# A quantised FFN behind cross-attention: the down weight prepared in the last attention batch, and the FFN's stages rebuilt

### What is the reference?

```python
# B=8 batches, 224 rows of x, 750 rows of ctx, D=512, INNER=1024 (16 heads of 64), I=1408, QMAX=127
x = x + cross_attention(ctx_1024, layernorm(x), cond)          # softmax over 974 keys
def act_q(x, clip):    # one scale for the whole tensor
    scale = sigmoid(clip) * max(abs(x)) / QMAX
    return clip_(round(x / scale), -QMAX - 1, QMAX) * scale
def weight_q(w):       # one scale for each row of w
    scale = max(abs(w), axis=1) / QMAX
    return clip_(round(w / scale), -QMAX - 1, QMAX) * scale
xq = act_q(layernorm(x), clip_x)
h = act_q(silu(xq @ weight_q(w_gate).T) * (xq @ weight_q(w_up).T), clip_down)
out = x + h @ weight_q(w_down).T
```

### Which lines change?

The attention's weights of Q, K and V lie in one buffer (`w_all`) in the order K, Q, V. In the last batch, from step 11 on, the raw down weight is loaded over the K and Q weights in four parts; VectorE finds the scales, ScalarE rounds and makes it whole. SyncE's transposes of the softmax in the last batch no longer wait for the transpose before on the same semaphore. In the FFN the down weight and the row tiles 4 to 15 are turned by DMA transposes in place of TensorE with a ScalarE copy; there are three PSUM slots for gate and up in place of two; the maxima are taken over 2 to 4 slices at once instead of one; rounding and making whole are divided otherwise between ScalarE and VectorE; the residual is added by VectorE; and matmuls whose results are not used are put on TensorE at the attention's end, at the FFN's start and around the hidden maximum.

```diff
@@ attention, SyncE
                     sp.wait_ge(p_lo_done, 2 * ts + a + 1)
-                    if ts >= LAST_BATCH:
-                        sp.wait_ge(p_turned[a], 16 * ts)
...
+                def load_down():
+                    sp.wait_ge(pj_full, freed(*(u for u in use_of if u[0] in "KQ" and u[1] == B - 1)))
+                    for k in range(C):
+                        sp.dma_start(d_raw[:, k, :], w_down[k * P:(k + 1) * P, :]).then_inc(d_loaded[k], 16)
...
+                    if ts == LAST_BATCH + ROWS_AT:
+                        load_down()
@@ attention, TensorE, at its end
+                for _ in range(30):
+                    nc.tensor.matmul(ob[0:QT, :], o_hi[:, 0, 0:QT], t["wo_hi"][:, 0, :], start=True, stop=True)
                 pe.wait_ge(top_spread, 1)
@@ attention, ScalarE
+                            last = u == ("O", B - 1, PAIRS - 1)
+                            if last:
+                                act.wait_ge(consts, 2)
+                                for k in range(C - 1):
+                                    round_down(k)
                             weighed(*u[1:])
+                            if last:
+                                round_down(C - 1)
+                                for k in range(C):
+                                    whole_down(k)
@@ attention, VectorE
+                            if u == ("O", B - 1, PAIRS - 1):
+                                for k in range(1, C):
+                                    down_scale(k)
                             weighed(*u[1:])
...
+                    if ts == 16 * B - 2:
+                        down_scale(0)
@@ FFN
-D_AT = dict(enumerate((18, 20, 27, 29)))
+HR = 3
+GUR = 3
+ROUND_BY_DVE = (0, 2)
+TOP_SPANS = [(g, i0, i1) for g in range(RG) for i0, i1 in (((0, 4), (4, 8), (8, NI)) if g < RG - 1 else ((0, 4), (4, 8), (8, 10), (10, NI)))]
+WHOLE_BY_DVE = (0, 5, 10, 15)
@@ FFN, SyncE
+                for m in range(TPG, NRT):
+                    sp.wait_ge(S["x_whole_a"], m - TPG + 1)
+                    sp.dma_start_transpose(xq_t[:, :, m * QT:(m + 1) * QT], x_int[q, m % 2, :]).then_inc(S[f"x_turned{m % 2}"], 16)
+                    if m < 2 * TPG:
+                        turn_down(m - TPG)
@@ FFN, GpSimd
-                    nc.gpsimd.tensor_tensor(o_rows[q, n % 2, :], o_rows[q, n % 2, :], x2[q, n, :], ALU.add).then_inc(S["out_ready"], 1)
@@ FFN, TensorE
+                keep_busy(28)
+                for m in range(TPG):
+                    turn_first(m)
...
-                    if n >= 2:
-                        pe.wait_ge(S["h_done"], n - 1)
+                    if n >= GUR:
+                        pe.wait_ge(S["h_done"], n - GUR + 1)
...
-                    for k, u in enumerate(TURNS):
-                        if u[0] == n:
-                            turn(k)
...
+                keep_busy(34)
                 share_top()
+                for _ in range(50):
+                    nc.tensor.matmul(dn[:, 0, 0:P], identb[:], identb[:], start=True, stop=True)
@@ FFN, ScalarE
+                for m in range(1, NRT):
+                    round_hidden(m)
+                    if m > 1 and m - 1 not in WHOLE_BY_DVE:
+                        whole_hidden(m - 1)
@@ FFN, VectorE
-                    if n:
-                        top_of(n - 1)
+                    for k, span in enumerate(TOP_SPANS):
+                        if NI * span[0] + span[2] == n:
+                            top_of(k)
...
-                    dve.wait_ge(S["h_clipped"], m + 1)
-                    nc.vector.tensor_scalar(whole, part, MAGIC, None, ALU.subtract).then_inc(S["h_whole"], 1)
...
+                    dve.wait_ge(S["down_free"], n + 2)
+                    nc.vector.tensor_tensor(o_rows[q, n % 2, :], o_rows[q, n % 2, :], x2[q, n, :], ALU.add).then_inc(S["out_ready"], 1)
```

More of the change, by code:

```diff
@@ L86, with in_order, down_views @@
 WT = 3
+def in_order(region, at, n, parts):
+    return region[:, at:at + n].rearrange("p (c e) -> p c e", c=parts)
+def down_views(t):
+    half = C * I
+    raw = t["w_all"][:, 0:2 * half].bitcast(F32).rearrange("p (r n) -> p r n", r=C)
+    whole = t["w_all"][:, 2 * half:3 * half].bitcast(BF16).rearrange("p (r n) -> p r n", r=C)
+    return raw, whole, t["w_all"][:, 3 * half:4 * half].bitcast(BF16).rearrange("p (i n) -> p i n", i=NI)
 def build(nc, x, ctx_1024, cond, w1, b1, w2, b2, wq, wkv, wo, clip_x, clip_down, w_gate, w_up, w_down, out):
@@ L105, in build @@
             t |= {
-                "wkv_hi": sb("wkv_hi", [P, C, 2 * INNER], F16), "wkv_lo": sb("wkv_lo", [P, C, 2 * INNER], F16),
-                "wq_hi": sb("wq_hi", [P, C, INNER], F16), "wq_lo": sb("wq_lo", [P, C, INNER], F16),
+                **{name: in_order(t["w_all"], k * C * INNER, C * INNER, C)
+                   for k, name in enumerate(("wk_hi", "wk_lo", "wq_hi", "wq_lo", "wv_hi", "wv_lo"))},
                 "wo_hi": sb("wo_hi", [P, PAIRS, D], F16), "wo_lo": sb("wo_lo", [P, PAIRS, D], F16),
@@ L118, in build @@
             prepare_weights(nc, t, done, x, ctx_1024, cond, w1, b1, w2, b2, wq, wkv, wo, clip_x, clip_down)
-            attention(nc, t, done, x, ctx_1024, w_gate, w_up, x2_dram, xn_dram, wgu_dram)
-        feed_forward(nc, t, done, x2_dram, xn_dram, wgu_dram, w_down, out)
+            attention(nc, t, done, x, ctx_1024, w_gate, w_up, w_down, x2_dram, xn_dram, wgu_dram)
+        feed_forward(nc, t, done, x2_dram, xn_dram, wgu_dram, out)
 def load_rows(nc, sp, rows, rows_loaded, x, ctx_1024, b):
@@ L240, in target @@
             kind, g, c = job
+            if kind == "kv":
+                kind, g = "kv"[g // 2], g % 2
             return t[f"w{kind}_{part}"][:, c, g * 512:(g + 1) * 512]
@@ L461, in steps, with attention @@
         yield t, t // 16, t % 16
-def attention(nc, t, done, x, ctx_1024, w_gate, w_up, x2_dram, xn_dram, wgu_dram):
+def attention(nc, t, done, x, ctx_1024, w_gate, w_up, w_down, x2_dram, xn_dram, wgu_dram):
     affine, scales, ident = t["affine"], t["scales"], t["ident"]
@@ L510, in attention @@
         y_top_ready, x_topped, top_spread, tops_shared, far_ready = sem("y_top_ready"), sem("x_topped"), sem("top_spread"), sem("tops_shared"), sem("far_ready")
+        d_loaded = [sem(f"d_loaded{k}") for k in range(C)]
+        d_inv_ready, d_rounded, d_whole = sem("d_inv_ready"), sem("d_rounded"), done["d_whole"]
         use_of, hi_of = {}, {}
@@ L528, in buffer_before, with turned_at @@
             return ts - 2
+        def turned_at(ts, a):
+            if ts < LAST_BATCH:
+                return p_turned[a], 16 * (ts + 1)
+            if spare(ts):
+                return spare_turned[a], 16 * ((ts - LAST_BATCH) // 2 + 1)
+            return p_turned[a], 16 * (LAST_BATCH + (ts - LAST_BATCH) // 2 + 1)
         def parts_of(ts):
@@ L742, in weigh @@
                     for a in range(2):
-                        pe.wait_ge(p_turned[a], 16 * (2 * pair + 2))
+                        pe.wait_ge(*turned_at(2 * pair + 1, a))
+                        if b == B - 1:
+                            pe.wait_ge(*turned_at(2 * pair, a))
                     pe.wait_ge(pj_free, freed(*(("V", b, i, p // 2) for i in range(NKT // 2))))
@@ L754, in weigh @@
                     ins.then_inc(pv_done, 1)
[L756 removed]
+                pe.wait_ge(consts, 2)
                 pe.wait_ge(cleared, 1)
@@ L813, in high_part @@
                     if before is not None:
-                        act.wait_ge(p_turned[a], 16 * (before + 1))
+                        act.wait_ge(*turned_at(before, a))
                     nc.scalar.activation(parts_of(ts)[0:QT, a, 0, 0:KEYS], probs_of(ts)[0:QT, a, :], ACT.Copy,
@@ L1082, in slice_of, with turned_rows, whole_tile @@
             return hidden[:, TPG * g:TPG * (g + 1), i, :]
+        def turned_rows(m):
+            if m < TPG:
+                return S["turned"], m + 1
+            return S[f"x_turned{m % 2}"], 16 * ((m - TPG) // 2 + 1)
+        def whole_tile(m):
+            own = [k for k in range(m + 1) if (k in WHOLE_BY_DVE) == (m in WHOLE_BY_DVE)]
+            return S["h_whole_v" if m in WHOLE_BY_DVE else "h_whole_a"], len(own)
         with nc.Block() as block:
@@ L1090, in load_weights, with turn_down @@
                             .then_inc(S[s], 16)
+                def turn_down(k):
+                    sp.wait_ge(done["d_whole"], k + 1)
+                    if k:
+                        sp.wait_ge(S["d_turned"], 16 * k)
+                    sp.dma_start_transpose(wd_t[:, :, k * P:(k + 1) * P], d_int[:, k, :]).then_inc(S["d_turned"], 16)
                 load_weights(0, FIRST_I, "wa_loaded")
                 load_weights(FIRST_I, NI, "wb_loaded")
[L1094 to L1097, removed]
+                sp.wait_ge(S["x_whole"], TPG)
+                load_group(nc, sp, t["rows"], done, xn_dram, 2)
+                for m in range(TPG, NRT):
[3 more added lines that the diff above has]
+                        turn_down(m - TPG)
+                    if m == 2 * TPG - 1:
```

(122 more changed lines are left out.)

107 lines of the change are left out of this document (50 added, 57 removed).

### What did one profiled run look like?

The page is one execution under the profiler, slowest core; times in us unless marked ns, Lnnn a source line. Parts: engine busy times, 40 slices in busy tenths (PEclk is TensorE's granted clock), DMA queues, the critical chain, the costliest instruction groups (busy, mean ns, idle before and its releaser), DMA issues. The chain is left out here.

```text
span 1494.6 us, 28851 instructions
## 1 busy us (share of the span) xinstructions
PE 1358.9 (91%) x11489; PEld 921.9 (62%) x11489; DVE 1174.0 (79%) x1929; ACT 1020.0 (68%) x1592; POOL 73.0 (5%) x238
## 2 busy tenths in 40 slices
PE   3496999999999999999999999999999999759877
PEld 2464677667766676667666766676667667535443
DVE  7746788878887888878887888888887788748778
ACT  2537786787677767776678667866787667626770
POOL 0000000100000000000000001000000000000025
PEclk9698999999999999999999999999999999879999
DMA  7015467766675666667666657676666496754222
GB/s 279 8 54 84 93 115 150 133 119 110 143 136 119 113 145 123 120 114 163 110 132 114 154 107 122 115 162 106 125 119 116 92 190 119 124 134 160 57 67 74
DMA packets 493856, 180.13 MB, mean 121 GB/s; under 512 B 468988, under 2 KB 471852, under 8 KB 492700
## 3 DMA queue, kind: packets, MB, share of 16 engines
q1 hardware_dynamic: 493724, 178.29, 58.9%
HBM read 46.92 MB, written 13.89 MB: 41 GB/s over the span
## 5 line engine op out<-in xcount | busy, mean ns | idle before, releaser
L815 ACT ACTIVATE p_parts<-probs,linv 112x974 f16<-112x974 f32 x240 | 260.2, 1104 | 102.9 <-DMA p_t<-p_parts 84.7
L961 DVE TENSOR_REDUCE mx<-sc 112x2 f32<-112x1948 f32 x128 | 279.5, 2184 | 53.5 <-PE sc L736 50.2
L972 DVE SCALAR_TENSOR_TENSOR p_parts<-probs,linv,p_parts 112x974 f16<-112x974 f32 x240 | 285.9, 1228 | 20.9 <-ACT p_parts L815 20.2
L806 ACT ACTIVATE probs<-sc,nbias,scales 112x974 f32<-112x974 f32 x240 | 276.7, 1160 | 34.6 <-DVE p_parts L972 27.7
L666 PE MATMUL pj<-wkv_hi,xt_hi 128*128 128x256 f16 x1024 | 279.9, 273 | 0.0
L667 PE MATMUL pj<-wkv_lo,xt_hi 128*128 128x256 f16 x1024 | 279.5, 273 | 0.0
L668 PE MATMUL pj<-wkv_hi,xt_lo 128*128 128x256 f16 x1024 | 279.4, 273 | 0.0
L666 PE MATMUL pj<-xt_hi,wkv_hi 128*128 128x487 f16 x512 | 190.8, 373 | 0.8 <-DVE xt_lo L937 0.4
L667 PE MATMUL pj<-xt_lo,wkv_hi 128*128 128x487 f16 x512 | 190.5, 372 | 0.0
L668 PE MATMUL pj<-xt_hi,wkv_lo 128*128 128x487 f16 x512 | 189.6, 370 | 0.0
L751 PE MATMUL ob<-p_t,v_hi 128*64 128x224 f16 x2048 | 161.1, 262 | 4.7 <-issue 3.6
(11 more groups left out here) (193 smaller groups left out, 2231.5 us busy)
## 6 DMA issues: line engine op xcount, KB each, us to landing
rows<-in_ctx SPq DMA_DIRECT2D x8, 1280.0 KB
kv_raw<-in_L_xcond_Wkv SPq DMA_DIRECT2D x4, 1024.0 KB, 9.1
p_t<-p_parts SPq DMA_TRANSPOSE x240, 4.7
rows<-in_x SPq DMA_DIRECT2D x8, 448.0 KB
x_res<-in_x SPq DMA_DIRECT2D x8, 448.0 KB, 3.9
x_scratch<-x_res SPq DMA_DIRECT2D x8, 448.0 KB, 4.3
xn_scratch<-x_res SPq DMA_DIRECT2D x8, 448.0 KB, 4.2
rows<-xn_scratch SPq DMA_DIRECT2D x8, 448.0 KB, 6.7
```

Source lines behind the costliest of these rows:

```text
L806: nc.scalar.activation(probs_of(ts)[0:QT, a, :].rearrange("q (n k) -> q n k", n=2), sc[0:QT, a, :, 0:KH], ACT.Exp, bias=nbias[0:QT, a:a + ...
L815: nc.scalar.activation(parts_of(ts)[0:QT, a, 0, 0:KEYS], probs_of(ts)[0:QT, a, :], ACT.Copy, scale=linv[0:QT, a:a + 1]).then_inc(p_hi_done, 1)
L961: nc.vector.tensor_reduce(mx[0:QT], sc[0:QT, :, :, 0:KH], AX.XY, ALU.max).then_inc(mx_ready, 1)
L972: nc.vector.scalar_tensor_tensor(parts_of(ts)[0:QT, a, 1, 0:KEYS], probs_of(ts)[0:QT, a, :], linv[0:QT, a:a + 1], parts_of(ts)[0:QT, a, 0, ...
```

### How fast was the old version?

| | before |
|---|---|
| median of 3 runs | 1491.59 us (1490.13 to 1496.63) |
| profiled execution, its own time | 1496.37 us |
| its span | 1494.6 us |
| mean granted TensorE clock | 0.972 |
| busy: TensorE, VectorE, ScalarE, GpSimd | 1358.9, 1174.0, 1020.0, 73.0 us |
| last matmul of the attention's output projection begins | at 1329.04 us |
| FFN's first operation / first gate matmul | 1338.99 / 1346.15 us |
| last unit ends, first down matmul begins | about 1429 / 1438.11 us |
| last residual sum by GpSimd | from 1487.81 us, 1.26 us |

### Did it help?

The edit saved 1.4% of the run time.

| | before | after |
|---|---|---|
| median | 1493.19 us (4 runs, 1490.13 to 1496.63) | 1472.02 us (4 runs, 1469.55 to 1473.76) |
| ratio | | 0.9855, 95% interval 0.9832 to 0.9879 |
| profiled execution, its own time | 1496.37 us | 1469.55 us |
| its span | 1494.6 us | 1467.6 us |

The kernel became 21.2 us faster, 1.4%. The two profiled executions differ by more, 27.0 us of span, since the one of before was among its slowest and the one of after its fastest. Of those 27.0 us, 3.0 lie ahead of the first softmax maximum (109.65 us before, 106.64 after), where the two kernels do nearly the same work; that start lies between 106.6 and 110.2 us in the eight traces of this study. So stages are compared by their lengths, not by their positions.

What follows compares the result with a forecast made beforehand. Preparation and TensorE's turns were taken to hold up the unit stage, VectorE to limit the down stage. 1491.6 - 16 (units) - 9 (down) - 1 (first tile) - 2 (FFN start) + 1 (attention) gave about 1465 us, range 1458 to 1474.

Steps and rivals of the forecast that it cites:

- Unit stage: FFN gate and up loop: without down-weight preparation and TensorE turns, with three PSUM slots, 85 us falls to 68.5, 16 us saved.
- strongest rival: FFN: twelve DMA row transposes come late, each holding TensorE 4.7 us, 56 us in all, giving 1521 us; chance of slower 0.02.
- Start of the FFN: At the FFN's start, shared rounding and a clock kept up by idle matmuls give about 2 us.
- Down stage: FFN down tiles: 12 of 16 made whole on ScalarE, addition on VectorE; 49 us falls to about 40, 9 us saved.
- rounding the first tile on VectorE: FFN, first down tile: rounding it on VectorE saves under 1 us more.
- Attention: Last batch: loading 2.9 MB delays some softmax transposes, the removed wait between transposes pays some back; 1 us of loss.
- The other half of this step: Attention's end: ScalarE's eight roundings fit its idle time, three in 9.63 us, five (about 7.5 us) just in 8.63 us.

### Why the prediction came close, and where its terms were off

The forecast was 1465 us, 1458 to 1474; the measured median is 1472.02 us for 1493.19 before. The time lies inside the range, 7 us above the forecast. The terms were off by up to 3 us each, and not all in one direction, so part of the closeness is luck.

**The main cause of the gain: VectorE no longer holds TensorE up in the FFN's two long stages.** By the two traces the unit stage, from the first gate matmul to the hidden maximum, fell from 87.0 to 73.3 us, and the down stage, from the first down matmul to the last scaling, from 51.6 to 39.4 us. TensorE is now busy in 70.5 of 71.0 us of the one and in 38.5 of 39.4 us of the other.

**Unit stage, 16 us expected, 13.6 measured.** The forecast said that the down weight's preparation, the turns on TensorE and the lack of a third slot held the matmuls up. The first was as said: with the preparation alone put back into the loop the stage took 83.8 us, 10.5 more; with its load left in attention it took 80.8 us, so 7.5 us are the work and 3.0 the load beside the row transposes. With two PSUM slots and a maximum for every slice as before, but the preparation outside, it took 72.5 us, so the third slot and the grouped maxima, which the forecast counted in, gain nothing there. The remaining 3 us could be TensorE's own turns, 4.3 + 4.2 us of its busy time in the loop of before by the trace, or the slots and maxima while the preparation is in the loop; neither was run. The size was off mainly by TensorE's clock: the forecast took 1.51 us for each of the 44 units of eight matmuls, but the first 11 took 19.06 us, 1.73 each. The granted clock was 0.50, the lower of its levels, 1.2 GHz, in the first four microseconds of the stage, after as before:

```profile
1346.00:1350.30 4.30, 4.15 (x12) 1.70 (x13) 0.90 (x2) 1.33 (x2) 0.00 (x0) 0.50 1.03 319
```

This is the kernel after, a stretch by its bounds, length, busy times, clock and DMA. The 28 idle matmuls ran from 1338.90 for 1.72 us; then TensorE mostly waited, 16 short transposes apart, and the clock was down when the gate matmuls began. The forecast's strongest rival, DMA transposes of rows that come late and hold TensorE for 56 us in all, did not come: the twelve landed in 2.4 us in the median, and TensorE waited for none of them in the chain that ended last.

**Start of the FFN, 2 us expected, nothing measured.** This step, shared rounding and a clock kept up by idle matmuls, failed. From the FFN's first operation to the first gate matmul took 7.2 us before and 7.3 after. What ended the wait after was the transfer of the first gate and up weights: it landed at 1346.01 us, the first gate matmul began at 1346.15, and ScalarE's last row copy had been done half a microsecond earlier (1344.95 + 0.54):

```profile
1339.25 6.76 DMA wgu_t<-gate_up_turned
```

Even faster rows would have gained nothing here. In the kernel before the same weights had landed at 1345.76 us, 0.4 us ahead of the first gate matmul, so that 0.4 us was all that faster rows could gain. ScalarE's branch had also got a table load of 1.28 us for its first silu; before, it did so behind the last row copy, while the first gate matmuls ran, and the change puts it ahead of ScalarE's rounding of the rows:

```profile
1338.86 1.28 ACT L1277 ACT_TABLE_LOAD   x1 [1.10 <-PEq L583]
```

The Trainium skill, ScalarE: Activation LUTs, section "What ACT_TABLE_LOAD costs", has about 1283 ns for the load, and the trace agrees.

**Down stage, 9 us expected, 12.2 measured.** The length after was forecast well, about 40 us for 39.4. The length before was misread. The forecast compared its 40 us for 16 tiles with a stretch of 49 us that holds only 15 tiles (165 matmuls at 11 each); all 16 took 51.6 us. That is 2.6 of the 3.2 us missed. On top, the forecast had under 1 us for rounding the first tile on VectorE; from the sharing of the hidden maximum among the partitions (the write of `spread`) to the first down matmul the time fell from 5.0 to 4.5 us.

The mechanism was right in that VectorE was the limit, but the forecast took VectorE's 1.77 us for making a tile whole as a price of the operation. It was one of company. In the kernel before, the first tile, made while GpSimd was idle, took 0.80 us, and each one during GpSimd's addition more than twice that:

```profile
1437.16 0.80 DVE L1298 TENSOR_SCALAR h_int<-hidden 128x1232 bf16<-128x1232 f32 x1
...
1443.52 0.79 DVE L1296 TENSOR_SCALAR hidden<-hidden 128x1232 f32<-128x1232 f32 x1
...
1444.35 1.75 DVE L1298 TENSOR_SCALAR h_int<-hidden 128x1232 bf16<-128x1232 f32 x1
```

```profile
1443.76 1.69 POOL L1115 TENSOR_TENSOR o_rows<-o_rows,x 112x512 f32<-112x512 f32 x1 [104.67 <-DVE o_rows L1307]
```

The addition begins during VectorE's clip and ends at 1445.45, and making whole, begun at 1444.35, ends 0.65 us later: VectorE seems to stand until GpSimd is done. The Trainium skill, SBUF — State Buffer, section "SBUF: two separate sides", says that GpSimd and VectorE, in some of VectorE's operations, share a pair of ports by a lock that the first of them holds for its whole instruction; with these operations among them, this trace agrees. With the addition on VectorE and all 16 tiles still made whole there, the rest of the change in place, the operation took 0.80 us and the stage 45.5 us, 6.1 less than before; with 12 of the tiles given to ScalarE as well it took 39.4 us, 6.0 less again. Of the 6.1 us about 2 agree with the first down tile: its 11 matmuls took 4.72 us before, where the granted clock had fallen, and 2.57 us behind the idle matmuls of the change (read where all tiles are made whole by VectorE, which enters the stage in the same way). That part was read from traces and not run by itself. What a third buffer for the rounded tiles, new in the change too, does in the other 4 was not run apart from the addition. With 12 tiles on ScalarE and the addition put back on GpSimd the stage took 43.5 us, 4.1 more than after, but by another path: the store behind GpSimd's slower sum came late, and VectorE waited 11.3 us for it.

**Attention, 1 us of loss expected, 3.3 in the two traces.** The forecast weighed the load's delay of the softmax's transposes against the wait removed between them. Neither size was right. The load lengthened one step of the last batch from 9.2 to 14.6 us, and to 14.5 us when only the load was there and the preparation was not: 2.9 MB in front of two transposes that TensorE waits for in order. With only the removed wait put in again the end of attention, from the last softmax maximum on, took 30.3 us, beside 30.2 without, so in the changed kernel its removal paid nothing back.

The kernel before took 32.3 us there, and the traces show where 1.8 us of the difference lie. The matmuls on the last transposed pair began 16.2 us after the last maximum before and 14.35 us after the change, in this order:

```profile
1322.90 0.33 PE L751 MATMUL ob<-p_t,v_hi 128*64 128x224 f16 x2 [3.12 <-issue]
```

```profile
1323.01 0.29 PE L789 MATMUL ob<-p_t,v_hi 128*64 128x224 f16 x2 [2.04 <-issue]
```

In the kernel before a transpose landed late, 6.8 us after its issue, and SyncE's wait held the last one 2.4 us for it. Why it landed late there and not in the kernels after, and how much the wait added, stays open. The end varies between 28.5 and 30.5 us in the kernels after, mostly by TensorE's clock: the 48 matmuls of that last pair took 4.15 us in the kernel after, at a granted clock of 0.59, and 2.49 us at 1.00 in the two kernels with the shortest ends. The other half of this step held: ScalarE's idle time ahead of the last pair and ahead of the normalisation took all eight operations, and 1.81 us of the latter's 8.63 were left.

**What the move of the down weight is worth by itself.** It saves 10.5 us in the unit stage and gives about 5 back in attention. With the preparation in the FFN the kernel took 1475.59 us, ratio to its runs of before 0.9864 (0.9844 to 0.9883); with the move 1472.02 us, 0.9855 (0.9832 to 0.9879). The intervals overlap: by times alone the move is not told from nothing, and the greater part of the measured gain is the rebuilt FFN's.

### What carries over to other kernels?

- Work moved off a bound stage takes its transfers with it. Look for what shares the queue at the new place: 2.9 MB ahead of two transposes cost 5 us here, half of what the move saved.
- A price read from a profile can be the price of company. Compare the same operation with its neighbour idle and busy before it is carried over: 0.80 and 1.75 us here.
- Count the tiles in a stretch before its length is set against a forecast for all of them: 15 tiles in 49 us were compared with 16 in 40 here.
- At a stage's entry list everything that must have come, transfers and table loads too, before a gain on one of the branches is counted; and keep a buffer's whole round, store included, in mind when an engine in it is exchanged.

### What did the runs show of the hardware?

- A row transpose by DMA (112 x 512, bf16) landed in 2.4 us in the median, one of 128 x 1408 in 3.6 us; issued beside a load of 2.9 MB, one of the former took up to 10.6 us to land.
- Idle matmuls ahead of a stage did not keep its clock up where a gap followed: 28 of 128 x 128 ended at 1340.6 us, 16 short transposes followed, and at 1346.15 us the clock was granted at half. 34 and 50 of them without such a gap ahead of the down stage kept it at 1.00 there (0.82 in the mean from 1431 to 1450 us before).
- The time ahead of the first softmax maximum varied by 3.6 us (106.6 to 110.2) between seven kernels whose instructions there are the same, more than several of the effects above.
